# Scores behind P times V, and both passes of the second gate ahead of the masked scores

## What was changed

Two calls change places. On TensorE the scores of tile t+2 come directly behind P times V and ahead of the up product of chunk b. On VectorE gated(b) comes ahead of scores_masked(t+2). No operation is added or removed, and the waits of each are the same.

```diff
--- before.py
+++ after.py
@@ -637,10 +637,10 @@
                     if b < FJ:
                         mlp_gate(m, b)
                     p_times_v(g, t)
+                    if t + 2 < TILES:
+                        scores(g, t + 2)
                     if b < FJ:
                         mlp_up(m, b)
-                    if t + 2 < TILES:
-                        scores(g, t + 2)
                     if t == 2:
                         mlp_gate(m, b + 1)
                     if more and t == 3:
@@ -1426,10 +1426,10 @@
                         x1_clamp(g, t - 1)
                     if b < FJ:
                         gate_up(m, b)
+                    if b < FJ:
+                        gated(m, b)
                     if t + 2 < TILES:
                         scores_masked(g, t + 2)
-                    if b < FJ:
-                        gated(m, b)
                     if not lead:
                         g_second(m, 2 * t)
```

## The computation

```python
def _adaln(x, c, norm_w, scale_w, scale_b, shift_w, shift_b):
    sc = jax.nn.silu(c)
    shift = sc @ shift_w.T + shift_b
    scale = jnp.clip(sc @ scale_w.T + scale_b + 1.0, 0.1, 10.0)
    norm = jnp.maximum(jnp.linalg.norm(x, axis=-1, keepdims=True) * x.shape[-1] ** (-0.5), EPS)
    return x / norm * norm_w * scale[:, None, :] + shift[:, None, :]

def _attention(x, attention_mask, qkv_w, proj_w, proj_b):
    # q, k, v: (B, HEADS, N, HEAD_DIM) out of x @ qkv_w.T
    attn = jnp.einsum('bhnd,bhmd->bhnm', q, k) * HEAD_DIM ** (-0.5)
    attn = jnp.where(mask == 0, -jnp.inf, attn)   # a row masked everywhere becomes 0
    p = jax.nn.softmax(attn, axis=-1)
    out = jnp.einsum('bhnm,bhmd->bhnd', p, v).transpose(0, 2, 1, 3).reshape(B, N, C)
    return out @ proj_w.T + proj_b

def _mlp(x, w1, b1, w2, b2):
    x1, x2 = jnp.split(x @ w1.T + b1, 2, axis=-1)
    return jax.nn.silu(x1) * x2 @ w2.T + b2

x = x + _attention(_adaln(x, c, ...), attention_mask, qkv_w, proj_w, proj_b)
x = x + _mlp(_adaln(x, c, ...), w1, b1, w2, b2)
```

## The kernel as it stood

| | before |
|---|---|
| median of 3 runs | 277.6 us (274.7 to 278.24) |
| profiled execution | 275.41 us, span 273.6 us |
| mean granted clock of TensorE | 0.986 |
| TensorE busy | 258.4 us (94%) |
| VectorE busy | 185.0 us (68%) |
| ScalarE busy | 156.0 us (57%) |
| GpSimd busy | 98.7 us (36%) |
| chain that ended last | PE 79%, DVE 7%, ACT 5%, issue 4% |

### Profiler output for the unedited kernel

How to read it: one execution, slowest core, us unless ns; L and a number is a source line. 1 busy time by engine, 2 the same in 40 slices (tenths; PEclk the granted TensorE clock), 3 DMA queues, 4 the chain that set the end, 5 groups by cost and what they waited for, 6 DMA issues and landing times.

```text
span 273.6 us, 7070 instructions
## 1 busy us (share of the span) xinstructions
PE 258.4 (94%) x2980; PEld 218.3 (80%) x2980; DVE 185.0 (68%) x292; ACT 156.0 (57%) x316; POOL 98.7 (36%) x96
## 2 busy tenths in 40 slices
PE   7899898988699799999999999999999999999995
PEld 7788786865577687999777889898787889988895
DVE  5664876455688786654699969564789875466653
ACT  5547574574548667445568884536566662255540
POOL 1366367402923462502324841503254532040000
PEclk9799999999799999999999999999999999999999
DMA  6943200000200000100300000100000000100002
GB/s 237 348 136 100 80 6 2 2 0 2 77 2 2 1 2 0 43 0 22 96 2 2 0 2 2 38 19 22 4 1 2 0 2 22 58 0 2 0 0 77
DMA packets 6798, 9.69 MB, mean 35 GB/s; under 512 B 1008, under 2 KB 5360, under 8 KB 6768
## 3 DMA queue, kind: packets, MB, share of 16 engines
q1 hardware_dynamic: 6480, 8.70, 9.7%
q10 hardware_dynamic: 288, 0.56, 0.5%
HBM read 7.15 MB, written 2.10 MB: 34 GB/s over the span
## 4 chain that ended last, share of the span: by engine, by line
PE 79%; DVE 7%; ACT 5%; issue 4%; DMA 2%; POOL 1%; SPq 1%; DVEq 0%; ACTq 0%; POOLq 0%
PE ps_m L310 26%; PE ps_m L607 12%; PE ps_a L310 11%; PE ps_c L554 4%; PE ps_a L517 3%; PE ps_c L531 2%; PE ps_a L499 2%; PE ps_c L310 2%; PE ps_a L607 2%; PE ps_c L607 2%; DMA mask_raw<-mask 2%; PE ps_a L367 1%; PE ps_c L540 1%; PE ps_c L562 1%; PE ps_a L420 1%
## 5 line engine op out<-in xcount | busy, mean ns | idle before, releaser
L310 PE MATMUL ps_m<-h_hi,w_hi 128*128 128x512 f32 x116 | 50.3, 434 | 2.2 <-ACT gate L902 1.5
L310 PE MATMUL ps_m<-h_lo,w_hi 128*128 128x512 f32 x116 | 46.1, 397 | 0.0
L310 PE MATMUL ps_m<-h_hi,w_lo 128*128 128x512 f32 x116 | 46.0, 396 | 0.0
L908 ACT ACTIVATE g_hi<-gate 128x512 fp32r<-128x512 f32 x32 | 20.3, 634 | 39.2 <-DVE gate L1395 39.2
L1037 POOL TENSOR_TENSOR s_sb<-s_sb,s_max 128x1024 f32<-128x1024 f32 x12 | 23.1, 1921 | 32.4 <-DVE s_max L1346 32.4
L1387 DVE SCALAR_TENSOR_TENSOR gate<-ps_m,vec,gate 128x512 f32<-128x512 f32 x28 | 20.9, 747 | 15.1 <-PE ps_m L310 12.4
L310 PEld LDWEIGHTS ps_m<-h_hi,w_hi 128*128 128x128 f32 x116 | 22.2, 192 | 8.3 <-ACT gate L902 1.9
L1059 POOL TENSOR_TENSOR g_lo<-gate,g_hi 128x512 fp32r<-128x512 f32 x12 | 15.9, 1324 | 35.7 <-ACT g_hi L908 35.7
L607 PE MATMUL ps_m<-w_hi,g_hi 128*128 128x256 f32 x96 | 27.8, 289 | 0.0
L607 PE MATMUL ps_m<-w_lo,g_hi 128*128 128x256 f32 x96 | 27.0, 281 | 0.0
L607 PE MATMUL ps_m<-w_hi,g_lo 128*128 128x256 f32 x96 | 27.0, 281 | 0.0
(11 more groups left out here) (186 smaller groups left out, 624.6 us busy)
## 6 DMA issues: line engine op xcount, KB each, us to landing
out<-y SPq DMA_DIRECT2D x16, 128.0 KB, 1.7
x_in<-x SPq DMA_DIRECT2D x3, 512.0 KB, 3.9
gate<-weights SPq DMA_DIRECT2D x2, 512.0 KB, 5.2
y<-weights SPq DMA_DIRECT2D x2, 512.0 KB, 5.0
w_raw<-weights SPq DMA_DIRECT2D x2, 512.0 KB, 4.3
w_raw<-weights SPq DMA_DIRECT2D x3, 256.0 KB, 5.1
x<-x SPq DMA_DIRECT2D x1, 512.0 KB, 4.2
s_sb<-mod_w ACTq DMA_DIRECT2D x1, 512.0 KB, 5.0
```

Of the source, the lines that this page charges most:

```text
L310: last = pe.matmul(dst, lhs[a][:, k, lhs_at], rhs[b][:, k, rhs_at], start=(k == 0 and (a, b) == PARTS[0]), stop=(k == n - 1 and (a, b) == ...
L908: act.activation(g_hi[:, j, :], gate[:, j % 2, :], ACT.Copy).then_inc(g_hi_done, 1)
```

## On the chip

Run time went up by 1.7%.

| | before | after |
|---|---|---|
| median | 277.92 us (274.7 to 279.21, 4 runs) | 281.0 us (279.9 to 283.29, 4 runs) |
| ratio | | 1.0167, 95% interval 1.0099 to 1.0236 |
| span of the profiled execution | 273.6 us | 278.1 us |
| TensorE busy | 258.4 us (94%) | 258.8 us (93%) |
| VectorE busy | 185.0 us | 188.3 us |

What follows compares the result with a forecast made beforehand. TensorE was taken to bound the kernel, with no gain there; gate waits of 4 x 0.2 = 0.8 us at most, weighted to about +0.3 us on 277.6 us, gave 277.9 us, range 274.9 to 279.8 us.

Steps and rivals of the forecast that it cites:

- at most 0.8 us of new waits: TensorE's next gate product waits about 0.2 us in four steps of groups two and three; weighted to about +0.3 us.
- TensorE would gain nothing in front of the projection: In all six steps the projection already waits for o_t, 1.0 us in total, so no gain was counted on TensorE.
- one switch from wide to small tiles fewer: On TensorE, one switch from wide matmuls to small tiles falls away, some 0.1 us, counted as no gain.
- the first pass of the step's second gate would start about 0.4 us later: On VectorE, the pass needs an up product ending about 0.6 us later; it starts near 138.6 instead of 138.2.
- g_lo of the first gate would end 0.4 us later: VectorE's g_lo ends near 141.75 instead of 141.32, delaying ScalarE's gate pass and TensorE's next gate product, about 0.2 us.
- everything else that slips: x1, row maximum and copies of P were said to have more than 0.4 us of room.
- The slip of 0.4 us: On VectorE, whatever follows the 1.28 us mask pass, now behind both gate passes, slips by about 0.4 us.
- The rival: VectorE's 0.4 us delays reciprocal, o_t and projection in six steps, adding with gates to 6 us, 283.5 us; chance 0.04.

## Review

### Why the prediction was wrong

The prediction said 277.9 us, a gain of nothing on TensorE and at most 0.8 us of new waits; the change took 281.0 us against 277.92 us, ratio 1.0167 (1.0099 to 1.0236). Below, "the stretch" is the time from the first sums of P of group 1 to the last projection of group 3, which holds all six changed steps: 150.05 us before, 154.84 us after, 4.79 us longer.

**The main cause.** VectorE works a gate in two passes: gate_up, here the first gate pass, multiplies by the up product, and gated, the second gate pass, multiplies by the tanh. The mask pass is the one instruction that computes the masked scores. The change pushes VectorE's masked scores past the moment at which TensorE needs them. TensorE's transposes of P for the next tile write into the PSUM banks that the mask pass reads, so they wait until the pass for the tile after it is done (the wait for s_masked in p_transposed). Before, the mask pass ended 1.62 us after the projection began and the transposes began at 2.35 us; they can begin 0.1 us after the pass, so some 0.63 us of room was there. The later up product took 0.52 us of it (the first gate pass starts 0.20 us after the projection instead of 0.32 us before it), and the second gate pass ahead of the mask pass 0.73 us. Together 1.25 us less 0.63 us of room is 0.62 us, which is what the trace shows: the transposes start at 2.97 us instead of 2.35 us. Over six steps the distance from projection to transposes grew by 3.41 us. Neither half alone does this: the stretch grew by 0.95 us with the scores moved alone and by 1.92 us with the gate passes moved alone. With the scores moved alone the kernel measured 0.9993 of before (0.9949 to 1.0037) and the pass ended at 2.14 us; with the gate passes moved alone it measured 1.0045 (0.9978 to 1.0111) and the pass ended at 2.36 us, the transposes at 2.45 us. And with the whole change kept but the mask pass put ahead of both gate passes, the kernel measured 0.9886 (0.9809 to 0.9963), and the stretch was 5.3 us shorter than with the change.

The Trainium skill, PSUM — Partial Sum Buffer, section "PSUM bank collisions raise a hardware error", says that two engines must not be on one bank and quadrant at once, whatever the columns. The wait here, between two instructions that share banks but no data, fits that. No run here shows a collision.

**The second cause.** With both gate passes early, GpSimd starts its g_lo while VectorE's own is still due. VectorE's g_lo then took 1.45 us instead of 0.69 us in three steps, and one second gate pass took 1.97 us beside a GpSimd subtraction of 1.91 us (another meeting than that of the g_lo passes; it stays when GpSimd's g_lo is held). The late g_lo holds ScalarE's next gate pass and, behind it, TensorE's next gate product. With GpSimd made to wait for VectorE's g_lo, and all else as in the change, g_lo was back at 0.68 us and the stretch was 1.54 us shorter, but still 3.25 us above before, with 3.42 us of growth between projection and transposes. So of the 4.79 us that the stretch grew, about 1.5 us are the meeting of the g_lo passes and about 3.2 us the rest, which is the late masks: it went with them when the mask pass was put first. The Trainium skill, SBUF — State Buffer, section "Who interferes with whom", says that a VectorE instruction with two SBUF inputs and a GpSimd instruction that reads SBUF exclude each other, and that the one that issues second waits. The trace agrees: GpSimd's 1.27 us pass, which started first, kept its usual length (1.27 to 1.30 us), and VectorE's went from 0.69 us to 1.45 us.

Point by point:

- That TensorE would gain nothing in front of the projection, as the projection waits for o_t in all six steps: right but for 0.1 us a step. o_t ended 3.03 us after the sums of P began, before and after, in the step shown. But the projection's weights loaded 0.23 us behind it before and 0.06 us behind it after. So the projection starts 3.15 or 3.16 us after the sums of P where it started at 3.25 to 3.27 us, in five of the six steps: the 0.1 us that the prediction had estimated for one switch from wide to small tiles fewer, and let go, was gained there. In the sixth it comes 0.47 us later.
- That the first pass of the step's second gate would start about 0.4 us later: right (0.41 us counted from the sums of P, 0.52 us from the projection).
- That g_lo of the first gate would end 0.4 us later and hold the next gate product by 0.2 us in four steps: the mechanism is right, the size is not. With the scores moved alone, where nothing meets, g_lo ended 0.52 us later counted from the projection, and the time from the transposes to the next sums of P grew by 0.35 us in each of the four steps. For the whole change the prediction left out that GpSimd's g_lo, made earlier by it, would meet VectorE's; g_lo ended 4.24 us after the projection's start instead of 2.82 us, 1.4 us later, and transposes to next sums of P grew by about 0.57 us in each of three steps and by 0.03 us in the fourth, where nothing met.
- That everything else that slips (the prediction named x1, the row maximum and the copies of P) has over 0.4 us of room: this is the step that failed most. The slip of 0.4 us was that of what comes behind the mask pass. The pass itself slips by 1.25 us, since it also lets the second gate pass by, and its reader on TensorE, the transposes with 0.63 us of room, was never looked at.
- The rival, that VectorE's lateness pushes the reciprocal and so o_t in all six steps: it happened in one step, 0.47 us. There the reciprocal began 1.43 us after the sums of P instead of 0.76 us, behind the second gate pass of 1.97 us; the cause was GpSimd's subtraction, not the slip of 0.4 us. The 6 us of this rival do not come out of its terms either: six times 0.4 us and the 0.8 us of the gates are 3.2 us, which would give 280.8 us. That this is near the measured 281.0 us is luck, as the time was lost elsewhere.

### What to carry to other kernels

When an instruction changes places in a queue, price the slip of the moved one and that of what stands behind it apart, and look up every reader of its semaphore, also those that wait only because they use the same banks. Where both an earlier event (scores done) and a later use (the masks) are free to move, serve first what has the least room: with the scores early, the mask pass first cost nothing, and the mask pass last made the stretch 4.8 us longer, about 1.5 us of it by the meeting with GpSimd. And an engine made early is not harmless: here the early g_lo of GpSimd doubled the time of VectorE's. A wait that the profile calls "issue" can be a wait for another engine: here TensorE's ended 0.10 us behind the end of VectorE's mask pass in all six steps, and moved when the pass was moved. And where executions of one kernel ran at different granted clocks, compare those of equal clock.

### What the runs showed of the hardware

Beside a GpSimd pass of 1.27 us that began 0.37 us earlier, VectorE's subtraction with both inputs in SBUF ended 0.55 us after GpSimd's (143.42 against 142.87), while alone it takes 0.69 us; one second gate pass, also with both inputs in SBUF, ended 0.54 us after GpSimd's 1.91 us pass (87.15 against 86.61). The mask pass, with one input in PSUM, kept its 1.28 us though GpSimd's g_lo began 0.45 us before its end. P times V and the scores are both made of small-tile matmuls. In the kernels with the scores directly behind P times V the projection began 3.15 to 3.17 us after the sums of P (but for the one step, in two of the kernels, that a late o_t held); in the two with the wide matmuls of the up product between them it began 3.24 to 3.27 us after, some 0.1 us a step later. Which part of the order gives the 0.1 us is not shown.
